# A transformer block's first MLP product: f32 against three products of f16 parts, with one launch moved by two slots

### Which function is being tuned?

```python
res = layernorm(x_tok, norm_w, norm_b)
q = jnp.einsum('bsc,hcd->bshd', res, Q_W) + Q_b          # k and v in the same way
qk = jnp.einsum('bshd,bthd->bhst', q, k) * scale
attn = jax.nn.softmax(qk, axis=-1)
o = jnp.einsum('bhst,bthd->bshd', attn, v)
o = jnp.einsum('bshd,hdc->bsc', o, O_W) + O_b
o = o + x_tok
m = layernorm(o, ln2_w, ln2_b)
m = jax.nn.gelu(m @ W1.T + b1, approximate=False) @ W2.T + b2
out = m + o
```

### Which lines change?

The product W1 reads the normalised image and the scaled weights as f16 parts, high and low, and sums high x high, high x low and low x high for each of the two blocks, in place of one f32 product a block (which runs as two instructions). ScalarE copies the normalised half to the high part in slots 18 and 20; VectorE subtracts it for the low part in the same slots. The normalised image now goes into `hidden`, and both parts into the bytes of `z2`. The weights are scaled by 16 and split once at the start; the step that adds the bias divides by 16. The second launch of slot 18 is made in slot 16.

```diff
-TWO_LAUNCHES = (0, 2, 5, 7, 8, 13, 18, 21, 24, 27, 29)
-FIRST_TWO_LAUNCHES = (0, 2, 4, 5, 7, 8, 9, 10, 13, 18, 21, 24, 27, 29)
+TWO_LAUNCHES = (0, 2, 5, 7, 8, 13, 16, 21, 24, 27, 29)
+FIRST_TWO_LAUNCHES = (0, 2, 4, 5, 7, 8, 9, 10, 13, 16, 21, 24, 27, 29)
-AFTER_EXP = {11: ["z_hi0"], 13: ["z_hi1"], 5: ["square1_0"], 6: ["square1_1"], 12: ["square2_0"], 14: ["square2_1"]}
+AFTER_EXP = {11: ["z_hi0"], 13: ["z_hi1"], 5: ["square1_0"], 6: ["square1_1"], 12: ["square2_0"], 14: ["square2_1"], 18: ["z2_hi0"], 20: ["z2_hi1"]}
...
+Z2_LO = {18: 0, 20: 1}
...
-        wo, w1t, w2t = (sb(n, [P, KB, C]) for n in ("wo", "w1t", "w2t"))
+        wo, w2t = (sb(n, [P, KB, C]) for n in ("wo", "w2t"))
+        w1_parts = [sb(f"w1_{p}", [P, KB, C], F16) for p in ("hi", "lo")]
...
+        z2_hi_ready = sem("z2_hi_ready")
+        z2_ready = sem("z2_ready")
+        w1_ready = sem("w1_ready")
...
+        w1t = w_scaled[1]
+        z2_parts = z2[:].bitcast(F16).rearrange("p k (h q t) -> p k h q t", h=HALVES, q=2)
...
+            def z2_hi(b, h):
+                wait_used(act, aux(b, f"VAR2_{h}"))
+                nc.scalar.activation(z2_parts[:, :, h, 0, :], hidden[:, :, half[h]], ACT.Copy).then_inc(z2_hi_ready, 1)
             def qk_hi(n, par, i, made):
...
                     for h in range(HALVES):
-            for m, w in enumerate((w1t, w2t)):
-                last = nc.scalar.activation(w[:].rearrange("p k c -> p (k c)"), scores_q[:, m, :], ACT.Copy)
+            for m, w in enumerate((w1t, w2t[:])):
+                last = nc.scalar.activation(w.rearrange("p k c -> p (k c)"), scores_q[:, m, :], ACT.Copy)
             def exponential(b, s, j):
...
+                elif what.startswith("z2_hi"):
+                    if has(b, "mlp"):
+                        z2_hi(b, int(what[-1]))
...
             for h in range(HALVES):
+            for h in range(HALVES):
+                z2_hi(B, h)
             for h in range(HALVES):
...
             def normalise(b, which, h):
-                xc = x1 if which == 1 else z2
+                xc, out = (x1, x1) if which == 1 else (z2, hidden)
                 for k in range(KB):
-                    last = nc.vector.tensor_tensor(xc[:, k, half[h]], xc[:, k, half[h]], aux_ps[:, var[0], :], ALU.mult)
+                    last = nc.vector.tensor_tensor(out[:, k, half[h]], xc[:, k, half[h]], aux_ps[:, var[0], :], ALU.mult)
+            def z2_lo(b, h):
+                dve.wait_ge(z2_hi_ready, HALVES * (b - 1) + h + 1)
+                for k in range(KB):
+                    last = nc.vector.tensor_tensor(z2_parts[:, k, h, 1, :], hidden[:, k, half[h]],
+                                                   z2_parts[:, k, h, 0, :], ALU.subtract)
+                last.then_inc(z2_ready, 1)
             def qk_lo(n, par, i, made, hi_too):
...
             def to_hidden(i, made):
-                nc.vector.tensor_scalar(hidden[:, k, half[h]], aux_ps[:, made[0], :], bb1[:, k:k + 1], None, ALU.add
+                nc.vector.tensor_scalar(hidden[:, k, half[h]], aux_ps[:, made[0], :], 1.0 / W_SCALE, bb1[:, k:k + 1],
+                                        ALU.mult, ALU.add
             def read_aux(task, b, par=0):
...
+                    if s in Z2_LO and has(b, "mlp"):
+                        z2_lo(b, Z2_LO[s])
...
             for k in range(KB):
-                nc.vector.tensor_scalar(w1t[:, k, :], w1t[:, k, :], lw[:, k:k + 1], None, ALU.mult)
+                last = nc.vector.tensor_scalar(w1t[:, k, :], w1t[:, k, :], lw[:, k:k + 1], W_SCALE, ALU.mult, ALU.mult)
+            last.then_inc(w1_ready, 1)
+            dve.wait_ge(w1_ready, 1)
+            nc.vector.tensor_copy(w1_parts[0][:], w1t).then_inc(w1_ready, 1)
+            dve.wait_ge(w1_ready, 2)
+            nc.vector.tensor_tensor(w1_parts[1][:], w1t, w1_parts[0][:], ALU.subtract).then_inc(w1_ready, 1)
...
             for h in range(HALVES):
+            for h in range(HALVES):
+                z2_lo(B, h)
...
                 elif task.startswith("W1"):
-                    wait_used(pe, aux(b, f"VAR2_{i // 2}"))
-                    last = yield from product(dst, w1t, i % 2, z2, i // 2)
+                    if n == i == 0:
+                        pe.wait_ge(w1_ready, 3)
+                    pe.wait_ge(z2_ready, HALVES * n + i // 2 + 1)
+                    for m, (k, zp, wp) in enumerate(SPLIT):
+                        last = mm(dst, w1_parts[wp][:, k, block_of[i % 2]], z2_parts[:, k, i // 2, zp, :],
+                                  m == 0, m == len(SPLIT) - 1)
+                        if m == len(SPLIT) // 2 - 1:
+                            yield
                 elif task.startswith("W2"):
```

### What does the profiler show before the change?

How to read it: one execution, slowest core, us unless ns; L and a number is a source line. 1 busy time by engine, 2 the same in 40 slices (tenths; PEclk the granted TensorE clock), 3 DMA queues, 4 the chain that set the end, 5 groups by cost and what they waited for, 6 DMA issues and landing times.

```text
span 2287.6 us, 32502 instructions
## 1 busy us (share of the span) xinstructions
PE 2166.3 (95%) x12240; PEld 732.6 (32%) x12240; DVE 1715.4 (75%) x1516; ACT 1533.9 (67%) x2619; POOL 1843.4 (81%) x552
## 2 busy tenths in 40 slices
PE   6788999999999999999999999999999999998988
PEld 3322333333333333323333333333333333332222
DVE  6777777777777777777777777777777777776745
ACT  3466776767677676766767677676766767666663
POOL 3578979989897998979889897998989799787820
PEclk8799999999999999999999999999999999999999
DMA  4101112111111211111121111211111120111100
GB/s 107 32 22 45 38 38 65 47 55 30 38 56 47 65 42 45 44 38 56 47 64 30 43 42 47 65 47 51 34 38 56 47 65 20 46 47 37 56 1 37
DMA packets 66009, 104.64 MB, mean 46 GB/s; under 512 B 23872, under 2 KB 24640, under 8 KB 65856
## 3 DMA queue, kind: packets, MB, share of 16 engines
q1 hardware_dynamic: 65856, 102.57, 15.9%
HBM read 35.14 MB, written 16.78 MB: 23 GB/s over the span
## 4 chain that ended last, share of the span: by engine, by line
PE 75%; ACT 10%; DVE 10%; issue 4%; POOL 1%; SPq 0%; DMA 0%; ACTq 0%; DVEq 0%; POOLq 0%
PE scores_pv L842 34%; PE aux_ps L842 32%; PE scores_q L842 9%; DVE maxima L689 6%; ACT expo L594 4%; ACT pair_sum L513 1%; ACT hidden L599 1%; DVE x L670 1%; ACT L639 1%; ACT L599 1%; DVE z L661 1%; POOL exp_sum L379 1%; ACT hidden L506 1%; DVE y L718 1%; DVE attended L713 0%
## 5 line engine op out<-in xcount | busy, mean ns | idle before, releaser
L594 ACT ACTIVATE expo<-scores_pv 128x512 f32<-128x512 f32 x2048 | 1150.3, 597 | 510.9 <-PE scores_pv L842 498.3
L689 DVE TENSOR_REDUCE maxima<-scores_q 128x3 f32<-128x1536 f32 (+1 forms) x677 | 1180.4, 1744 | 335.7 <-PE scores_q L842 332.8
L379 POOL TENSOR_TENSOR exp_sum<-exp_sum,expo 128x2048 f32<-128x2048 f32 x294 | 1332.5, 4532 | 39.1 <-ACT expo L594 1.7
L842 PE MATMUL scores_pv<-q_stack,k_stack 97*128 97x512 f16 x2048 | 701.4, 385 | 41.0 <-ACT expo L594 33.0
L842 PE MATMUL scores_pv<-expo,v_tok 128*32 128x512 f32 x4096 | 547.0, 606 | 0.0
L379 POOL TENSOR_TENSOR exp_sum<-expo 128x2048 f32<-128x2048 f32 x62 | 281.2, 4536 | 250.8 <-PE aux_ps L842 238.1
L842 PEld LDWEIGHTS scores_pv<-q_stack,k_stack 97*128 97x128 f16 x2048 | 186.3, 97 | 662.2 <-ACT expo L594 491.6
L842 PE MATMUL scores_q<-k_hi,q_hi 32*128 32x512 f16 x2015 | 266.6, 386 | 42.4 <-DVE maxima L689 40.7
L842 PEld LDWEIGHTS scores_q<-k_hi,q_hi 32*128 32x128 f16 x2015 | 68.6, 91 | 392.1 <-issue 351.5
L842 PE MATMUL aux_ps<-pair_sum,mean_ones 128*128 128x256 f32 x496 | 144.2, 398 | 16.7 <-DVE x L670 7.1
L842 PE MATMUL aux_ps<-attended,wo 128*128 128x512 f32 x256 | 133.2, 605 | 2.2 <-DVE attended L713 2.2
(11 more groups left out here) (105 smaller groups left out, 1869.0 us busy)
## 6 DMA issues: line engine op xcount, KB each, us to landing
x<-in_x_dram SPq DMA_DIRECT2D x16, 1024.0 KB, 5.0
q_stack<-q_hi SPq DMA_DIRECT2D x256, 64.0 KB, 2.0
k_stack<-k_hi SPq DMA_DIRECT2D x256, 64.0 KB, 2.0
y<-in_x_dram SPq DMA_DIRECT2D x15, 1024.0 KB, 5.0
out_dram<-y SPq DMA_DIRECT2D x30, 512.0 KB, 2.8
k_stack<-k_lo SPq DMA_DIRECT2D x128, 64.0 KB, 2.0
q_stack<-q_lo SPq DMA_DIRECT2D x128, 64.0 KB, 2.0
x<-in_x_dram SPq DMA_DIRECT2D x2, 512.0 KB, 4.2
```

The source lines that it names most:

```text
L379: add(exp_sum[:], first, expo[:, t % RING], ALU.add).then_inc(tiles_added, 1)
L594: nc.scalar.activation(expo[:, s % RING, j, :], scores_t[:, (COL_TILES * s + j) % BANKS_T, :], ACT.Exp, scale=SCALE).then_inc(exp_ready, 1)
L689: nc.vector.tensor_reduce(maxima[:, of[0]:of[-1] + 1], banks[:, 0:len(of), :], AX.X, ALU.max).then_inc(max_ready, 1)
L842: return nc.tensor.matmul(dst, lhs, rhs, start=start, stop=stop, skip_group_check=True)
```

### What were the times without the change?

| what | value |
|---|---|
| time, median of 3 runs | 2292.08 us (2289.74 to 2293.25) |
| the profiled execution | 2289.65 us, span 2287.6 us |
| TensorE (PE) busy | 2166.3 us, 95% |
| VectorE (DVE) busy | 1715.4 us, 75% |
| ScalarE (ACT) busy | 1533.9 us, 67% |
| GpSimd (POOL) busy | 1843.4 us, 81% |
| chain that ended last | PE 75%, ACT 10%, DVE 10%, issue 4%, POOL 1% |
| products W1 (aux_ps<-z,w1t) | 256 instructions, 131.6 us busy |

### Faster or slower?

The kernel now needs 6.5% more time.

| | before | after |
|---|---|---|
| time, median | 2292.66 us | 2441.47 us |
| ratio of the runs, 95% interval | | 1.0648 (1.0629 to 1.0666) |
| the profiled execution's span | 2287.6 us | 2440.9 us |
| mean granted TensorE clock, share of full speed | 0.986 | 0.954 |
| VectorE busy | 1715.4 us | 1880.7 us |

The kernel is 149 us slower: 9.9 us for each of the 15 images whose MLP runs beside attention.

The account below looks back on a forecast made before the run. It took TensorE as the bound, ScalarE and VectorE close behind: 1.7 - 0.3 - 0.45 - 0.4 = about 0.55 us an image, 8 us in 15, less 1 us each for last image and opening, about -6 us; put slightly lower, 2284 us (2268 to 2298).

Parts of the forecast that it names:

- The f16 products save 0.42 us each, 1.7 us an image: W1 products on TensorE's chain: six f16 products taking 1.30 us replace f32 instructions taking 1.72 us; about 26 us for 15 images.
- Four subtractions of 0.6 to 0.7 us, taken from the normalising multiplication: VectorE's added work per image for the low part, each subtraction estimated at 0.6 to 0.7 us from the normalising multiplication.
- VectorE paces slots 19 to 22 and takes back 0.3 us: Slots 19 to 22: shorter products use up VectorE's idle time, and slot 21 with two maxima may bind; 0.3 us off.
- Slots 16 to 18 lose 0.45 us by ScalarE's copy to the high part and 0.4 us by the moved launch: Copy ahead of slot 18's exponentials and logarithm costs 0.45 us; slot 16 launch delays first logarithm 0.8 us, 0.4 given back.
- The sum of about -6 us: Whole kernel: 8 us saved in 15 images, against about +1 us for the last image and 1 us of weight splitting.
- The way to the other side, 2301 us, by ScalarE's logarithms coming late and by VectorE's pace: Strongest contrary case: logarithms delayed a full 1 us, VectorE pacing slots 19 to 22, 0.6 us lost an image; slower 0.17.

### Why was the prediction wrong?

The prediction was 2284 us, 2268 to 2298; it came to 2441. The main cause is one instruction: VectorE's subtraction for the low part of the normalised image reads both inputs from SBUF and stands still while one of GpSimd's additions, 4.5 us each, runs. All 64 of them took 167.9 us; at the 0.68 us of the multiplication beside them they would take 43.5 us. With the same number of subtractions reading one input from PSUM (the low part was then not the true one), the kernel took 2287.35 us, and a pair of them that ran wholly inside one of GpSimd's additions took 1.28 us; with both inputs in SBUF but GpSimd's additions there cut to a sixteenth (part of the denominators left out), 2290.33 us in one run, while the same cut gave the kernel before nothing (2293.3 us). With four such subtractions an image put into the kernel before, read by nobody, it took 2474.65 us in one run. The first two show that the loss needs the two inputs and GpSimd at once, the third that no more is needed for a loss of this size.

The Trainium skill states this in "SBUF — State Buffer", section "Who interferes with whom": a VectorE instruction with two SBUF inputs contends with a GpSimd instruction that reads SBUF, and issue order decides which of the two blocks. The traces agree: in one pair the first subtraction, begun while an addition of GpSimd ran, took 2.08 us and ended 0.54 us after that addition's end; the second, begun 0.33 us after the start of the next addition, took 4.99 us and ended 0.54 us after the end of that one.

Point by point:

- **The f16 products save 0.42 us each, 1.7 us an image: right.** With the subtraction reading PSUM, a product's two halves took 0.65 us each on the chain, and from the first of the four to the first scores of slot 23 it was 16.1 us against 17.9 us before, in one image of each.
- **Four subtractions of 0.6 to 0.7 us, taken from the normalising multiplication: the step that failed.** That multiplication has one input in PSUM. They took 2.66 us on average and up to 5.0 us, in pairs of 7.0 and 6.3 us in one image. The trace of the kernel before had fitting rows, two subtractions with both inputs in SBUF at its start, shown below; they were not used.
- **VectorE paces slots 19 to 22 and takes back 0.3 us: missed, on the other side.** Without the standstill the whole saving arrived in these slots, 1.8 us.
- **Slots 16 to 18 lose 0.45 us by ScalarE's copy to the high part and 0.4 us by the moved launch: right in kind, the copy's part too small.** With the subtraction reading PSUM, this stretch, from the start of slot 15's last product to the first W1 product, took 16.75 us against 15.53 us, 1.2 us more. The moved launch alone cost 6.4 us in the kernel before, 0.43 us an image. That leaves about 0.8 us for the copy and all else in the stretch, an estimate by difference.
- **The sum of about -6 us:** it is what the kernel does when the standstill is taken out, 2287.35 us against 2293.74 us of the kernel before in the same series. That this fits so closely is in part luck: the 0.3 us that was not lost in slots 19 to 22 and the 0.4 us that was lost beyond the estimate in slots 16 to 18 cancel. The mechanism that the prediction left out is over 20 times as large as its sum.
- **The way to the other side, 2301 us, by ScalarE's logarithms coming late and by VectorE's pace:** the wrong one, and far too small.

The fitting rows of the kernel before, VectorE's and then GpSimd's (start us, us, instruction):

```profile
19.85 0.68 DVE L794 TENSOR_TENSOR wq_lo<-y,wq_hi 128x512 f16<-128x512 f32 x1
20.45 1.64 DVE L794 TENSOR_TENSOR wk_lo<-y,wk_hi 128x512 f16<-128x512 f32 x1
```

```profile
19.86 1.68 POOL L472 TENSOR_TENSOR z_lo<-x,z_hi 128x512 f16<-128x512 f32 x1 [7.07 <-ACT z_hi L538]
```

The subtraction begun just ahead of GpSimd's instruction took 0.68 us; the one begun while that ran took 1.64 us, and ended at 22.09 us, 0.55 us after the end of that.

From the first W1 product to slot 23, one image took 26.1 us in place of 17.9. Part of that is TensorE's clock. After being busy for 0.72 of 4 us it ran for 8 us at a granted clock of 0.50, the 1.2 GHz level, and three f16 products took 1.39 us in place of 0.65. The Trainium skill's "TensorE: Matmul & The Clock Gate", section "What's actually happening", says of the throttle that "activity releases the throttle"; the windows agree: 0.50 over the 8 us, of which TensorE was busy for 7.54, and then 1.00 over 4.5 us, busy throughout. How the 149 us divide between standing still and the slow clock was not measured: no run here had the one without the other. The profiles allow an estimate. With the same 12368 matmuls TensorE was busy for 2206.5 us in the changed kernel, and for 2146.2 us with the subtraction reading PSUM; it was idle for 234.4 and 142.3 us. So about 92 of the 152 us between these two profiles were idle time, and about 60 us slower matmuls, whose ends are modelled.

The moved launch, which costs 6 us alone, is worth more than it costs in the changed kernel: with it back in slot 18 the kernel took 2486.91 us, 1.083 times the kernel before in place of 1.065, and the chain of one image shows one more maximum behind the subtractions.

### What carries over to other kernels?

Price a VectorE operation from a row with the same operands in the same memories, not only the same shape: with both inputs in SBUF beside a busy GpSimd, one of 0.68 us took up to 5.0 us. Before adding one, look at what GpSimd does in that slot and how long its single instructions are; one input from PSUM was enough to be free of it here, in a run whose low part was not the true one; no run here has both the right f16 product and no standstill. In a list worked in order, the cost is the longest instruction ahead of what others wait for: spare subtractions that nobody read cost 181 us, where those in use cost 149 us with the launch in slot 16 and 192 us with it in slot 18, where it was beside the spare ones.

### What did the hardware show?

- VectorE and GpSimd took turns in slot 18: between two subtractions issued one behind the other GpSimd's next addition (start 1185.55 us) came in, so that the pair paid the rest of one addition and all of another, 7.00 us. A pair in slot 18 of an earlier image (start 451.15 us) took 7.00 us in the same way.
- GpSimd lost little by it: the addition that came between took 4.78 us in place of 4.54, and none of the 294 like it took more than 5.03 us.
